# A graph layer on one core: half of the adjacency tiles loaded through ScalarE, the x^T copies given to VectorE, the weights to GpSimd

## The chip, the cores and the metric

The kernel runs on one core of a Trainium2 chip. The metric is the device time of one execution in microseconds; the kernel before took 76.39 us (median of three executions, 76.0 to 77.0).

## What is computed

x is 1354 x 128, the adjacency matrix `adj` 1354 x 1354 with entries 0 and 1, the three weights 128 x 128, all float32.

```python
A2 = A @ A
A3 = A2 @ A
f = (A @ x @ W1 + A2 @ x @ W2 + A3 @ x @ W3) / 3.0
out = layernorm(x + f)        # over the 128 features, eps 1e-5
```

## The kernel before

The products are nested from the inside (Horner): v0 = x W3, v1 = x W2 + A v0, v2 = x W1 + A v1, and x + A v2 / 3 is normalised. So A is used in three passes over the same tiles in SBUF, and is loaded once.

The 1354 rows are laid out as G = 4 groups of SPAN = 352 rows (the last one 298), and T = 11 tiles take 32 rows of each group. A tile of A (`a_nat[:, t]`) is filled by four DMAs, one for each group g of columns; each writes 32 partitions in rows of 352 elements, 1408 bytes (g = 3: 298). Tiles 9 and 10 have only three row groups.

A tile goes through three engines before TensorE can use it. VectorE turns it in 32 x 32 blocks (`turn_a(t)`, line 335), ScalarE copies the result into `a_t` (`store_at(t)`, line 261), TensorE multiplies it with the 11 tiles of a factor (line 521). `turn_a(t)` waits until all four DMAs of its tile have landed (`a_in[t]` at 64).

The factors are kept as a high and a low half, side by side. v0 is made at the start: TensorE transposes x (line 486), ScalarE copies x^T out of PSUM in three pieces (line 279), TensorE multiplies with W3 (line 495), ScalarE writes the high half (line 282), VectorE the low half (line 341). After each row tile of a pass VectorE adds up the result (line 353), ScalarE rounds it to the high half of the next factor (line 293) and GpSimd makes the low half (line 250).

The order of TensorE is the list `order`, worked out ahead: first x W2 for four tiles, then pass 0 tile by tile, with pieces of pass 1 of the first four row tiles behind each, then the rest of pass 1 and pass 2. The order is fixed: TensorE never takes later work while it waits for a tile. Every engine executes its own program in order, and its DMA issues stand in that order too.

SyncE issues two of the four loads of x (line 211) and then all 44 loads of A (line 216) with no wait between them. ScalarE issues the other two loads of x and W3 (lines 273, 274). GpSimd issues the last ten rows of x (`REST`, line 235), W1 and W2 (line 244) and the last ten rows of A (line 246).

Of the kernel before, what the change touches and what calls it, by code (L numbers as in the profile page):

```python
# [11 lines left out]
ACT = mybir.ActivationFunctionType  # L12
# [3 lines left out]
Q = 32  # L16
G = P // Q
EPS = 1e-5
LEAD = 2
WARM = 10  # L20
SLOTS = 4

# [4 lines left out]
def gnn_resnorm(nc: bass.Bass, x: bass.AP, adj: bass.AP, w1: bass.AP, w2: bass.AP, w3: bass.AP, out: bass.AP):  # L29
# [6 lines left out]
    N, F = x.shape  # L36
# [3 lines left out]
    TF = TAIL // Q  # L40
    REST = TAIL - TF * Q
    assert F == P and 0 < REST and TF < T

    with ExitStack() as ctx:  # L44
# [11 lines left out]
        x_sb = sb("x_sb", [P, T, F], F32)  # L56
        x_t = sb("x_t", [P, T, P], F32)
        w_sb = sb("w_sb", [P, 3, F], F32)
# [27 lines left out]
        XG = [(a, min(a + XB, T)) for a in range(0, T, XB)]  # L86
# [24 lines left out]
        for t in range(T):  # L111
# [26 lines left out]
        assert verdict < 3 * T - 1  # L138


        warm_ready, ident_ready, pads_ready, columns_ready, consts_ready = map(
            sem, ("warm_ready", "ident_ready", "pads_ready", "columns_ready", "consts_ready"))
        x_in, x_rest_in, w3_in, w12_in = map(sem, ("x_in", "x_rest_in", "w3_in", "w12_in"))
        a_rest_in = sem("a_rest_in")
        a_in = [sem(f"a_in{t}") for t in range(T)]
# [51 lines left out]
        def in_bank(ps, k):  # L197

            return ps[:, 0:k * P].rearrange("p (t n) -> p t n", n=P)
# [8 lines left out]
        @block.sync  # L208
        def _(sp):
            for dst, src in x_dmas[:G // 2]:  # L210
                sp.dma_start(dst, src).then_inc(x_in, 16)  # L211
            for t in range(T):
                tile = a_dmas(t)
                for g in (0, 2, 1, 3):
                    dst, src = tile[g]
                    sp.dma_start(dst, src).then_inc(a_in[t], 16)  # L216
            for need, dst, src in sp_out:
                sp.wait_ge(y_ready, need)
                sp.dma_start(dst, src).then_inc(sp_out_done, 16)
            sp.wait_ge(flag_ready, 1)  # L220
            general = sp.value_load(flag[0:1, 0:1], min_val=0, max_val=1)
            with sp.If(general > 0):
                sp.wait_ge(y_ready, 2 * T)
                for _, dst, src in sp_out + pool_out:
                    sp.dma_start(dst, src).then_inc(sp_out_done, 16)
                sp.wait_ge(sp_out_done, 16 * (2 * len(sp_out) + len(pool_out)))
            sp.wait_ge(sp_out_done, 16 * len(sp_out))
            sp.wait_ge(pool_out_done, 16 * len(pool_out))

        @block.gpsimd  # L230
        def _(pool):

            nc.gpsimd.memset(x_sb[(G - 1) * Q:, TF:, :], 0.0).then_inc(pads_ready, 1)
            pool.wait_ge(pads_ready, 1)
            pool.dma_start(x_sb[(G - 1) * Q:(G - 1) * Q + REST, TF, :], x[N - REST:N, :]).then_inc(x_rest_in, 16)
            nc.gpsimd.memset(ident[:], 0.0).then_inc(ident_ready, 1)
            pool.wait_ge(ident_ready, 1)
            nc.gpsimd.affine_select(out=ident[:], in_=ident[:], compare_op=ALU.not_equal, fill=1.0, base=0,
                                    pattern=[[-1, P]], channel_multiplier=1).then_inc(ident_ready, 1)
            pool.wait_ge(ident_ready, 2)  # L240
            nc.gpsimd.memset(a_nat[:, TF:, G - 1, :], 0.0).then_inc(pads_ready, 1)
            pool.wait_ge(pads_ready, 2)
            for i, w in enumerate((w1, w2)):
                pool.dma_start(w_sb[:, i, :], w).then_inc(w12_in, 16)
            for dst, src in a_rest:
                pool.dma_start(dst, src).then_inc(a_rest_in, 16)
            for n in range(2 * T):
                p, t = divmod(n, T)
                pool.wait_ge(high_ready, n + 1)
                nc.gpsimd.tensor_tensor(v[p + 1][:, t, 1, :], u_sb[:, n % SLOTS, :], v[p + 1][:, t, 0, :].bitcast(F32),  # L250
                                        ALU.subtract).then_inc(low_ready, 1)
            for need, dst, src in pool_out:
                pool.wait_ge(y_ready, need)
                pool.dma_start(dst, src).then_inc(pool_out_done, 16)  # L254

        @block.scalar
        def _(act):
            def store_at(t):

                act.wait_ge(at_turned, t + 1)  # L260
                nc.scalar.activation(a_t[:, t, :, :], a_turned[:, t % NT, :, :], ACT.Copy).then_inc(at_ready, 1)  # L261

            def check_low(k):

                if k:
                    act.wait_ge(lowsum_act, k)
                i = act_checks[k]
                nc.scalar.activation(low_out[:, :], low_words(i), ACT.Copy,  # L268
                                     accum_out=low_sum[:, i:i + 1]).then_inc(lowsum_act, 1)


            for dst, src in x_dmas[G // 2:]:
                act.dma_start(dst, src).then_inc(x_in, 16)
            act.dma_start(w_sb[:, 2, :], w3).then_inc(w3_in, 16)
            act.wait_ge(consts_ready, 1)
            nc.scalar.activation(std[:, 0:1], eps[:, :], ACT.Sqrt)
            for i, (a, b) in enumerate(XG):
                act.wait_ge(xt_done, i + 1)
                nc.scalar.activation(x_t[:, a:b, :], in_bank(xt_ps[i], b - a), ACT.Copy).then_inc(xt_ready, 1)
            for i, (a, b) in enumerate(XG):  # L280
                act.wait_ge(v0_done, i + 1)
                nc.scalar.activation(v[0][:, a:b, 0, :], in_bank(v0_ps[i], b - a), ACT.Copy).then_inc(v0_high, 1)
                if i == 0:
                    store_at(0)
            for t in range(1, LEAD):
                store_at(t)

            def high(n):
                p, t = divmod(n, T)
                act.wait_ge(sum_ready, n + 1)  # L290
                if p == 1:
                    act.wait_ge(mm_done, T)
                nc.scalar.activation(v[p + 1][:, t, 0, :], u_sb[:, n % SLOTS, :], ACT.Copy).then_inc(high_ready, 1)  # L293

            for n in range(2 * T):
                if 0 <= n - ACT_FROM < len(act_checks) - ACT_LAST:
                    check_low(n - ACT_FROM)
                if n + LEAD < T:
                    store_at(n + LEAD)
                high(n)  # L300

            def root(n):
                t = n % T
                act.wait_ge(mom_ready, n + 1)
                nc.scalar.activation(std[:, t:t + 1], moments[:, t, 1:2], ACT.Sqrt, bias=eps[:, :]).then_inc(std_ready, 1)  # L305

            for k in range(len(act_checks) - ACT_LAST, len(act_checks)):
                check_low(k)
            for t in range(T):
                root(t)  # L310
            act.wait_ge(flag_ready, 1)
            general = act.value_load(flag[0:1, 0:1], min_val=0, max_val=1)
            with act.If(general > 0):
                for t in range(T):
                    root(T + t)

        @block.vector
        def _(dve):
            nc.vector.memset(warm[:], 0.0).then_inc(warm_ready, 1)  # L319
            nc.vector.memset(eps[:], EPS).then_inc(consts_ready, 1)  # L320
            nc.vector.memset(ones[:], 1.0).then_inc(consts_ready, 1)

# [4 lines left out]
            def turn_a(t):  # L327
                dve.wait_ge(a_in[t], 16 * G)
                if t == TF:
                    dve.wait_ge(a_rest_in, 16 * len(a_rest))  # L330
                dve.wait_ge(pads_ready, 2)
                dve.wait_ge(columns_ready, 2)
                if t >= NT:
                    dve.wait_ge(at_ready, t - NT + 1)
                nc.vector.transpose(a_turned[:, t % NT, :, :].rearrange("p s (h r) -> p h s r", r=Q),  # L335
                                    a_nat[:, t, :, :].rearrange("p h (s c) -> p h s c", c=Q)).then_inc(at_turned, 1)

            turn_a(0)
            for i, (a, b) in enumerate(XG):
                dve.wait_ge(v0_high, i + 1)  # L340
                nc.vector.tensor_tensor(v[0][:, a:b, 1, :], in_bank(v0_ps[i], b - a), v[0][:, a:b, 0, :].bitcast(F32),
                                        ALU.subtract).then_inc(v0_ready, 1)
                if i == 0:
                    turn_a(1)
            for t in range(2, LEAD + 1):
                turn_a(t)

            def add_up(n):
# [125 lines left out]
        def _(pe):  # L474
# [2 lines left out]
            for i in range(WARM):  # L477
                nc.tensor.matmul(bank[4 + i % 4][:, :], warm[:, 0:P], warm[:, :], start=True, stop=True)  # L478
            pe.wait_ge(ident_ready, 2)
            pe.wait_ge(pads_ready, 1)  # L480
            pe.wait_ge(x_in, 16 * len(x_dmas))
            pe.wait_ge(x_rest_in, 16)

# [17 lines left out]
            for n, s0, s1 in order:  # L501
                p, t = divmod(n, T)
# [70 lines left out]
```

## Time and profile before

| | |
|---|---|
| three executions | 76.39 us median (76.0 to 77.0) |
| profiled execution, own time | 76.92 us |
| its span, first to last instruction | 75.3 us |
| mean granted clock of TensorE | 0.962 of full speed |
| TensorE busy | 60.2 us (80%) |
| VectorE busy | 49.5 us (66%) |
| ScalarE busy | 37.7 us (50%) |
| GpSimd busy | 17.4 us (23%) |
| HBM read | 8.22 MB |

Busy times are unions of the instructions' spans; DMA issues on a sequencer are not counted as busy. Shares of DMA are the time that packets took over 16 DMA engines, so that packets that overlap on an engine bring a share over 1. In rows of a timeline, the bracket at the end is the idle time of that engine just before the row and what ended it.

### The profile page before, as it was taken

Reading aid. Unit: us, or ns where it says so; the run is one execution under the profiler, and the core shown is the slowest. Engines: PE = TensorE matmul, PEld = TensorE weight load, DVE = VectorE, ACT = ScalarE, POOL = GpSimd, SP = SyncE. Lnnn points to the kernel's source line nnn. Section 1 sums busy time; section 2 is a strip of 40 time slices with the busy share of each in tenths; the row PEclk is TensorE's granted clock in tenths of the full one; section 3 lists DMA queues with packets and bytes.
Section 4 is the critical chain, followed back from the end, with each engine's and each line's share of the span. In section 5 each row is a group of like instructions: output and inputs, shape, how many; then the busy total and the mean of one; then the engine's idle time right before and its main releaser. Section 6 shows DMA issues by size and latency. Waiting matters only on the chain.

```text
span 75.3 us, 1311 instructions
## 1 busy us (share of the span) xinstructions
PE 60.2 (80%) x452; PEld 55.5 (74%) x452; DVE 49.5 (66%) x119; ACT 37.7 (50%) x76; POOL 17.4 (23%) x40
## 2 busy tenths in 40 slices
PE   3978938089998975579799999999999999996000
PEld 1327927089997964569799999999999999995000
DVE  2900290995875728769997639972499878868800
ACT  0704638157358443484889529996199331211300
POOL 5797000000220220202224204337420003003200
PEclk9999999956999999999999999999999999999985
DMA  0999999999999999993000000000000004005120
GB/s 6 289 245 242 232 223 239 256 253 253 253 255 259 249 255 253 265 256 95 1 0 9 4 0 0 0 4 0 0 9 0 0 0 103 1 0 134 50 64 29
DMA packets 9189, 9.01 MB, mean 120 GB/s; under 512 B 1090, under 2 KB 9118, under 8 KB 9182
## 3 DMA queue, kind: packets, MB, share of 16 engines
q1 hardware_dynamic: 8046, 8.22, 47.2%
q10 hardware_dynamic: 816, 0.39, 2.1%
q0 software_dynamic: 320, 0.31, 1.7%
q8 instruction: 4, 0.07, 0.3%
q14 instruction: 3, 0.02, 0.1%
HBM read 8.22 MB, written 0.69 MB: 118 GB/s over the span
## 4 chain that ended last, share of the span: by engine, by line
PE 40%; SPq 24%; DMA 17%; issue 6%; DVE 4%; ACT 2%; POOL 1%; POOLq 1%
PE bank L521 37%; SPq L216 23%; DMA a_nat<-in_adj_dram 17%; PE bank L510 3%; DVE a_turned L335 2%; ACT a_t L261 2%; SPq L211 1%; POOL out_dram L254 1%; POOLq L44 1%; DVE t_sb L385 0%; DVE y_sb L377 0%; DVE stats L397 0%; DVE moments L401 0%; PE bank L529 0%; DVE y_sb L392 0%
## 5 line engine op out<-in xcount | busy, mean ns | idle before, releaser
L521 PE MATMUL bank<-v_even,a_t 128*128 128x256 f32 x242 | 33.6, 295 | 5.6 <-ACT a_t L261 3.2
L521 PEld LDWEIGHTS bank<-v_even,a_t 128*128 128x128 f32 x242 | 31.1, 199 | 6.9 <-ACT a_t L261 4.2
L335 DVE STREAM_TRANSPOSE a_turned<-a_nat 128x1408 f32<-128x1408 f32 x11 | 18.1, 1644 | 12.9 <-DMA a_nat<-in_adj_dram 12.9
L261 ACT ACTIVATE a_t<-a_turned 128x1408 fp32r<-128x1408 f32 x11 | 15.2, 1379 | 13.3 <-DVE a_turned L335 13.3
L521 PE MATMUL bank<-v_odd,a_t 128*128 128x256 f32 x121 | 17.5, 288 | 0.0
L521 PEld LDWEIGHTS bank<-v_odd,a_t 128*128 128x128 f32 x121 | 15.6, 191 | 0.0
L250 POOL TENSOR_TENSOR v_odd<-u_sb,v_odd 128x128 fp32r<-128x128 f32 x11 | 5.1, 462 | 31.1 <-ACT v_odd L293 31.1
L353 DVE TENSOR_REDUCE u_sb<-bank 128x128 f32<-128x256 f32 x22 | 8.7, 405 | 5.2 <-PE bank L521 4.1
L268 ACT ACTIVATE low_out<-a_nat 128x704 bf16<-128x704 uint16 x12 | 9.3, 779 | 0.1
L510 PE MATMUL bank<-w_sb,x_t 128*128 128x128 f32 x44 | 7.6, 276 | 1.2 <-DMA w_sb<-in_L_gnn_W_dram 1.2
L358 DVE TENSOR_REDUCE low_sum<-a_nat 128x1 f32<-128x704 uint16 x10 | 8.6, 875 | 0.0
L305 ACT ACTIVATE std<-moments,eps 128x1 f32<-128x1 f32 x11 | 3.2, 293 | 9.1 <-DVE moments L401 9.1
L510 PEld LDWEIGHTS bank<-w_sb,x_t 128*128 128x128 f32 x44 | 6.3, 192 | 1.4 <-DMA w_sb<-in_L_gnn_W_dram 1.4
L250 POOL TENSOR_TENSOR v_even<-u_sb,v_even 128x128 fp32r<-128x128 f32 x11 | 5.0, 463 | 7.2 <-ACT v_even L293 7.2
L293 ACT ACTIVATE v_even<-u_sb 128x128 fp32r<-128x128 f32 x11 | 3.2, 304 | 3.8 <-DVE u_sb L353 3.7
L254 POOL DMA_DIRECT2D out_dram<-y_sb x3 | 1.7, 579 | 14.4 <-DVE y_sb L377 14.4
L478 PE MATMUL bank<-warm 128*128 128x512 bf16 x10 | 4.1, 589 | 1.2 <-DVE warm L319 1.2
L385 DVE SCALAR_TENSOR_TENSOR t_sb<-bank,x_sb 128x128 f32<-128x128 f32 x11 | 3.2, 289 | 1.9 <-PE bank L521 1.9
L478 PEld LDWEIGHTS bank<-warm 128*128 128x128 bf16 x10 | 1.3, 143 | 3.4 <-issue 2.2
L293 ACT ACTIVATE v_odd<-u_sb 128x128 fp32r<-128x128 f32 x11 | 3.3, 296 | 1.1 <-DVE u_sb L353 0.9
L377 DVE TENSOR_SCALAR y_sb<-y_sb,moments,rstd 128x128 f32<-128x128 f32 x11 | 3.6, 323 | 0.1
L392 DVE SCALAR_TENSOR_TENSOR y_sb<-bank,t_sb 128x128 f32<-128x128 f32 x11 | 3.0, 276 | 0.0
(33 smaller groups left out, 31.7 us busy)
## 6 DMA issues: line engine op xcount, KB each, us to landing
a_nat<-in_adj_dram SPq DMA_DIRECT2D x27, 176.0 KB, 9.3
a_nat<-in_adj_dram SPq DMA_DIRECT2D x9, 149.0 KB, 9.8
a_nat<-in_adj_dram SPq DMA_DIRECT2D x6, 132.0 KB, 9.8
x_sb<-in_x_dram SPq DMA_DIRECT2D x2, 176.0 KB, 3.6
out_dram<-y_sb SPq DMA_DIRECT2D x5, 64.0 KB
out_dram<-y_sb SPq DMA_DIRECT2D x5, 48.0 KB
a_nat<-in_adj_dram SPq DMA_DIRECT2D x2, 111.8 KB, 10.4
x_sb<-in_x_dram ACTq DMA_DIRECT2D x1, 176.0 KB, 3.4
```

Source lines behind the costliest of these rows:

```text
L216: sp.dma_start(dst, src).then_inc(a_in[t], 16)
L250: nc.gpsimd.tensor_tensor(v[p + 1][:, t, 1, :], u_sb[:, n % SLOTS, :], v[p + 1][:, t, 0, :].bitcast(F32), ALU.subtract).then_inc(low_ready, 1)
L261: nc.scalar.activation(a_t[:, t, :, :], a_turned[:, t % NT, :, :], ACT.Copy).then_inc(at_ready, 1)
L268: nc.scalar.activation(low_out[:, :], low_words(i), ACT.Copy, accum_out=low_sum[:, i:i + 1]).then_inc(lowsum_act, 1)
L293: nc.scalar.activation(v[p + 1][:, t, 0, :], u_sb[:, n % SLOTS, :], ACT.Copy).then_inc(high_ready, 1)
L335: nc.vector.transpose(a_turned[:, t % NT, :, :].rearrange("p s (h r) -> p h s r", r=Q), a_nat[:, t, :, :].rearrange("p h (s c) -> p h s c" ...
L353: nc.vector.tensor_reduce(u_sb[:, n % SLOTS, :], bank[bank_of(n)][:, 0:2 * F].rearrange("p (h f) -> p f h", h=2), AX.X, ALU.add).then_inc( ...
L358: nc.vector.tensor_reduce(low_sum[:, i:i + 1], low_words(i), AX.X, ALU.max).then_inc(lowsum_dve, 1)
L377: nc.vector.tensor_scalar(y_sb[:, t, :], y_sb[:, t, :], moments[:, t, 0:1], rstd[:, t:t + 1], ALU.subtract, ALU.mult).then_inc(y_ready, 1)
L478: nc.tensor.matmul(bank[4 + i % 4][:, :], warm[:, 0:P], warm[:, :], start=True, stop=True)
L510: nc.tensor.matmul(ps[:, 0:F], x_t[:, t, :], w_sb[:, 1 - p, :], start=True, stop=False, skip_group_check=True)
L521: mm = nc.tensor.matmul(ps, a_t[:, t, s, :], v[p][:, s, :, :].rearrange("p h f -> p (h f)"), start=(p == 2 and s == 0), stop=(s == T - 1), ...
```

## The change

Three edits to the opening of the program, up to the first tiles of A.

1. Loads. For tiles 0 to 6 (`SHARED = 7`) groups 0 and 1 of A are issued by SyncE and groups 2 and 3 by ScalarE, in four places of ScalarE's program; from tile 7 on SyncE issues all four. W3 goes from ScalarE to GpSimd, where it is the first instruction; W2 is now issued ahead of W1. The last ten rows of x go from GpSimd to SyncE, between x and A; the clearing of the padding behind them goes from GpSimd to VectorE.
2. x^T is copied out of PSUM by VectorE instead of ScalarE.
3. The three pieces of the high half of v0 stand together on ScalarE, ahead of `store_at(0)`, and the three pieces of the low half together on VectorE, between `turn_a(0)` and `turn_a(1)`.

```diff
         def _(sp):
             for dst, src in x_dmas[:G // 2]:
                 sp.dma_start(dst, src).then_inc(x_in, 16)
+            sp.wait_ge(x_pad_ready, 1)
+            sp.dma_start(x_sb[(G - 1) * Q:(G - 1) * Q + REST, TF, :], x[N - REST:N, :]).then_inc(x_rest_in, 16)
             for t in range(T):
                 tile = a_dmas(t)
-                for g in (0, 2, 1, 3):
+                for g in (0, 1) if t < SHARED else (0, 2, 1, 3):
...
         def _(pool):
-            nc.gpsimd.memset(x_sb[(G - 1) * Q:, TF:, :], 0.0).then_inc(pads_ready, 1)
-            pool.wait_ge(pads_ready, 1)
-            pool.dma_start(x_sb[(G - 1) * Q:(G - 1) * Q + REST, TF, :], x[N - REST:N, :]).then_inc(x_rest_in, 16)
+            pool.dma_start(w_sb[:, 2, :], w3).then_inc(w3_in, 16)
...
-            for i, w in enumerate((w1, w2)):
+            for i, w in ((1, w2), (0, w1)):
...
+            def load_right(a, b):
+
+                for t in range(a, b):
+                    for dst, src in a_dmas(t)[G // 2:]:
+                        act.dma_start(dst, src).then_inc(a_in[t], 16)
+
             for dst, src in x_dmas[G // 2:]:
                 act.dma_start(dst, src).then_inc(x_in, 16)
-            act.dma_start(w_sb[:, 2, :], w3).then_inc(w3_in, 16)
+            load_right(0, 3)
             act.wait_ge(consts_ready, 1)
             nc.scalar.activation(std[:, 0:1], eps[:, :], ACT.Sqrt)
-            for i, (a, b) in enumerate(XG):
-                act.wait_ge(xt_done, i + 1)
-                nc.scalar.activation(x_t[:, a:b, :], in_bank(xt_ps[i], b - a), ACT.Copy).then_inc(xt_ready, 1)
+            load_right(3, 5)
             for i, (a, b) in enumerate(XG):
                 act.wait_ge(v0_done, i + 1)
                 nc.scalar.activation(v[0][:, a:b, 0, :], in_bank(v0_ps[i], b - a), ACT.Copy).then_inc(v0_high, 1)
-                if i == 0:
-                    store_at(0)
+            store_at(0)
+            load_right(5, 6)
             for t in range(1, LEAD):
                 store_at(t)
+            load_right(6, SHARED)
...
         def _(dve):
             nc.vector.memset(warm[:], 0.0).then_inc(warm_ready, 1)
+            nc.vector.memset(x_sb[(G - 1) * Q:, TF:, :], 0.0).then_inc(x_pad_ready, 1)
...
+            for i, (a, b) in enumerate(XG):
+                dve.wait_ge(xt_done, i + 1)
+                nc.vector.tensor_copy(x_t[:, a:b, :], in_bank(xt_ps[i], b - a)).then_inc(xt_ready, 1)
             turn_a(0)
             for i, (a, b) in enumerate(XG):
                 dve.wait_ge(v0_high, i + 1)
...
-                if i == 0:
-                    turn_a(1)
-            for t in range(2, LEAD + 1):
+            for t in range(1, LEAD + 1):
                 turn_a(t)
```

ScalarE's program from its first DMA to the first copy of a tile, before:

```order
L273 DMA x_sb<-in_x_dram 32x11x128
L273 DMA x_sb<-in_x_dram 32x9x128
L274 DMA w_sb<-in_L_gnn_W_dram 128x128
L276 ACT_TABLE_LOAD
L276 ACTIVATE std<-eps 128x1
L279 ACTIVATE x_t<-bank 128x512 x2
L279 ACTIVATE x_t<-bank 128x384
L282 ACTIVATE v_even<-bank 128x4x128
L261 ACTIVATE a_t<-a_turned 128x1408
```

ScalarE's program in the changed kernel, from the table load to the last right half; ahead of it stand the same two loads of x and six loads of A (tiles 0 to 2, groups 2 and 3):

```order
L283 ACT_TABLE_LOAD
L283 ACTIVATE std<-eps 128x1
L277 DMA a_nat<-in_adj_dram 32x4x352
L277 DMA a_nat<-in_adj_dram 32x4x298
L277 DMA a_nat<-in_adj_dram 32x4x352
L277 DMA a_nat<-in_adj_dram 32x4x298
L287 ACTIVATE v_even<-bank 128x4x128 x2
L287 ACTIVATE v_even<-bank 128x3x128
L262 ACTIVATE a_t<-a_turned 128x1408
L277 DMA a_nat<-in_adj_dram 32x4x352
L277 DMA a_nat<-in_adj_dram 32x4x298
L262 ACTIVATE a_t<-a_turned 128x1408
```

The x^T copies have left ScalarE; the loads of tiles 3 and 4 stand ahead of v0, those of tile 5 behind the first copy into `a_t`, those of tile 6 behind the second (the row after the last one shown).

VectorE's program from its last clearing to the third turned tile, before and then in the changed kernel:

```order
L325 MEMSET a_nat 32x2x3x54
L335 STREAM_TRANSPOSE a_turned<-a_nat 128x4x11x32
L341 TENSOR_TENSOR v_even<-bank,v_even 128x4x128
L335 STREAM_TRANSPOSE a_turned<-a_nat 128x4x11x32
L341 TENSOR_TENSOR v_even<-bank,v_even 128x4x128
L341 TENSOR_TENSOR v_even<-bank,v_even 128x3x128
L335 STREAM_TRANSPOSE a_turned<-a_nat 128x4x11x32
```

```order
L332 MEMSET a_nat 32x2x3x54
L347 COPY x_t<-bank 128x512 x2
L347 COPY x_t<-bank 128x384
L342 STREAM_TRANSPOSE a_turned<-a_nat 128x4x11x32
L351 TENSOR_TENSOR v_even<-bank,v_even 128x4x128 x2
L351 TENSOR_TENSOR v_even<-bank,v_even 128x3x128
L342 STREAM_TRANSPOSE a_turned<-a_nat 128x4x11x32 x2
```

The second and third piece of v0's low half stood behind the turning of tile 1 and now stand ahead of it; three copies have come in ahead of tile 0.

## Rows read from the trace of the kernel before

**Rows 1.** Page, 40 slices of 1.9 us: DMA rate.
```profile
GB/s 6 289 245 242 232 223 239 256 253 253 253 255 259 249 255 253 265 256 95 1 0 9 4 0 0 0 4 0 0 9 0 0 0 103 1 0 134 50 64 29
```

**Rows 2.** Chain that ended last, in order of time: start us, us, what.
```profile
20.59 12.58 DMA a_nat<-in_adj_dram
...
33.19 1.66 DVE a_turned L335
...
34.87 1.39 ACT a_t L261
...
36.30 2.06 PE bank L521 x15
```

**Rows 3.** Waits: engine and line, waited for: us in total, times, longest.
```profile
DVE a_turned L335 <- DMA a_nat<-in_adj_dram: 12.9, 8, 5.2
...
PE bank L521 <- ACT a_t L261: 3.2, 5, 1.6
...
PE bank L521 <- DVE v_even L341: 2.3, 1, 2.3
```

**Rows 4.** Page, DMA issues: count, KB each, median us to landing.
```profile
a_nat<-in_adj_dram SPq DMA_DIRECT2D x27, 176.0 KB, 9.3
a_nat<-in_adj_dram SPq DMA_DIRECT2D x9, 149.0 KB, 9.8
...
w_sb<-in_L_gnn_W_dram POOLq DMA_DIRECT2D x2, 64.0 KB, 6.6
```

**Rows 5.** Stretches: engines' busy us (instructions), granted clock, DMA share, GB/s.
```profile
4.00:5.00 1.00, 1.00 (x4) 0.30 (x2) 0.00 (x0) 0.00 (x0) 1.00 (x3) 1.00 1.21 266
5.00:6.00 1.00, 0.28 (x3) 0.06 (x1) 0.00 (x0) 0.00 (x0) 1.00 (x2) 1.00 1.08 226
...
9.00:10.00 1.00, 1.00 (x10) 0.89 (x8) 1.00 (x1) 0.15 (x1) 0.00 (x0) 1.00 1.06 208
...
20.00:22.00 2.00, 2.00 (x17) 1.87 (x16) 1.22 (x3) 1.58 (x2) 0.24 (x1) 1.00 1.09 252
...
28.00:30.00 2.00, 1.26 (x11) 1.07 (x9) 1.74 (x2) 0.54 (x1) 0.00 (x0) 1.00 1.10 257
```

**Rows 6.** DMA queues from 3 to 5 us: packets, MB, share of 16 engines.
```profile
DMA packets 1038, 0.59 MB, mean 293 GB/s; under 512 B 88, under 2 KB 1038, under 8 KB 1038
...
q1 hardware_dynamic: 509, 0.34, 67.4%
q10 hardware_dynamic: 497, 0.24, 49.6%
```

**Rows 7.** Timeline of the opening: start us, us, engine, line, what, idle before.
```profile
1.69 14.76 SPq L216 DMA_DIRECT2D a_nat<-in_adj_dram  x28
1.73 0.48 ACTq L274 DMA_DIRECT2D w_sb<-in_L_gnn_W_dram  x1
...
5.98 1.39 PE L486 MATMUL bank<-ident,x_sb 128*128 128x128 f32 x11 [0.71 <-DMA x_sb<-in_x_dram]
6.64 1.47 ACT L279 ACTIVATE x_t<-bank 128x512 f32<-128x512 f32 x3 [2.90 <-PE bank L486]
...
8.88 1.65 DVE L335 STREAM_TRANSPOSE a_turned<-a_nat 128x1408 f32<-128x1408 f32 x1 [5.21 <-DMA a_nat<-in_adj_dram]
10.45 0.65 DVE L341 TENSOR_TENSOR v_even<-bank,v_even 128x512 fp32r<-128x512 f32 x1
...
13.00 1.65 DVE L335 STREAM_TRANSPOSE a_turned<-a_nat 128x1408 f32<-128x1408 f32 x1 [1.90 <-DMA a_nat<-in_adj_dram]
14.57 1.12 DVE L341 TENSOR_TENSOR v_even<-bank,v_even 128x512 fp32r<-128x512 f32 x2
```

**Rows 8.** Timeline: VectorE turns tiles 3, 5 and 6 of A.
```profile
18.43 1.65 DVE L335 STREAM_TRANSPOSE a_turned<-a_nat 128x1408 f32<-128x1408 f32 x1 [0.78 <-DMA a_nat<-in_adj_dram]
...
23.88 1.65 DVE L335 STREAM_TRANSPOSE a_turned<-a_nat 128x1408 f32<-128x1408 f32 x1 [0.77 <-DMA a_nat<-in_adj_dram]
...
27.78 1.65 DVE L335 STREAM_TRANSPOSE a_turned<-a_nat 128x1408 f32<-128x1408 f32 x1 [1.94 <-DMA a_nat<-in_adj_dram]
```

More of the change, by code:

```diff
@@ L21 @@
 SLOTS = 4
+SHARED = 7
 def gnn_resnorm(nc: bass.Bass, x: bass.AP, adj: bass.AP, w1: bass.AP, w2: bass.AP, w3: bass.AP, out: bass.AP):
@@ L138, in gnn_resnorm @@
         assert verdict < 3 * T - 1
-        warm_ready, ident_ready, pads_ready, columns_ready, consts_ready = map(
-            sem, ("warm_ready", "ident_ready", "pads_ready", "columns_ready", "consts_ready"))
+        warm_ready, ident_ready, x_pad_ready, pads_ready, columns_ready, consts_ready = map(
+            sem, ("warm_ready", "ident_ready", "x_pad_ready", "pads_ready", "columns_ready", "consts_ready"))
         x_in, x_rest_in, w3_in, w12_in = map(sem, ("x_in", "x_rest_in", "w3_in", "w12_in"))
@@ L241, in _ @@
             nc.gpsimd.memset(a_nat[:, TF:, G - 1, :], 0.0).then_inc(pads_ready, 1)
-            pool.wait_ge(pads_ready, 2)
-            for i, w in enumerate((w1, w2)):
+            for i, w in ((1, w2), (0, w1)):
                 pool.dma_start(w_sb[:, i, :], w).then_inc(w12_in, 16)
+            pool.wait_ge(pads_ready, 1)
             for dst, src in a_rest:
@@ L330, in turn_a @@
                     dve.wait_ge(a_rest_in, 16 * len(a_rest))
-                dve.wait_ge(pads_ready, 2)
+                dve.wait_ge(pads_ready, 1)
                 dve.wait_ge(columns_ready, 2)
@@ L479, in _ @@
             pe.wait_ge(ident_ready, 2)
-            pe.wait_ge(pads_ready, 1)
+            pe.wait_ge(x_pad_ready, 1)
             pe.wait_ge(x_in, 16 * len(x_dmas))
```

## The prediction

> **What bounds the kernel now.** I read the chain that ended last first. Walked back from the end, it lies on TensorE without a gap from 36.30 us on; ahead of that stand ScalarE's copy of tile 8 (1.39 us), VectorE's turning of it (1.66 us, from 33.19) and a DMA of A that was issued at 20.59 and landed at 33.16 [rows 2]. So the kernel has two halves. Up to 33.2 us it waits for A, and from 36.3 us TensorE works off what is left. The end lies at tile 8's landing plus 75.3 - 33.16 = 42.1 us.
>
> Is anything else late in the first half? In the waits, VectorE's turning stood still for A's DMAs 8 times, 12.9 us together, and TensorE waited five times, 3.2 us, for a copied tile [rows 3]. The timeline says the same tile by tile: tiles 1, 3, 5 and 6 are turned in the moment their DMA lands (idle of 0.77 to 1.94 us that the DMA ended), at 13.00, 18.43, 23.88 and 27.78 us [rows 7, 8]. Between tiles 3 and 5 that is (23.88 - 18.43) / 2 = 2.73 us a tile. (Tile 6 took 3.90 us, 1.2 more, once; I build nothing on it and leave it in.)
>
> And what limits the DMAs? Not their issue. SyncE needs about half a microsecond for one (28 in 14.76 us), while a load needs 9.3 us from issue to landing [rows 4, 7]; the one of tile 8 waited 12.58 us [rows 2]. A queue that is so far ahead is never empty. The stretches show DMA engines with a share of 1.09 and 1.10 and 252 and 257 GB/s in mid stream [rows 5], and the page's slices stay between 249 and 265 GB/s from 13 to 34 us [rows 1]. A full tile is 3 x 176.0 + 149.0 = 677 KB [rows 4], 0.693 MB; at 255 GB/s that takes 2.72 us, which is the 2.73 us above. A's rate sets the first half.
>
> **The change part by part.** *The opening.* The ten rows of x leave GpSimd; at best TensorE's transposes lose their wait of 0.71 us [rows 7]. x^T goes to VectorE: on ScalarE three copies took 1.47 us; VectorE's nearest row on the same banks is 0.65 us for a subtraction of 512 columns [rows 7], so 0.5 to 2.0 us for the three, and I take 1.8. VectorE was idle for 5.21 us ahead of tile 0 [rows 7], so this is hidden. Without that cover it would put tile 0 back by at most 1.8 us.
>
> v0's low half: before, its last two pieces (1.12 us) stood behind the turning of tile 1, and TensorE waited 2.3 us for them [rows 3, 7]. Now tile 0 is turned from about 8.9 to 10.5 us, and three pieces (0.65 + 1.12 = 1.77 us) end at about 12.3 us instead of 15.7. That wait of 2.3 us goes. What is late next? Tile 1, whose turning starts at its landing, 13.00; with 1.65 us on VectorE and 1.39 on ScalarE, TensorE gets it at 16.0. Then tile 2, and so on: each tile is given to TensorE 3.1 us after its landing. TensorE's order is fixed, so time won in tile 0 can't be spent on later work. It becomes a wait for tile 1. All of the opening's gains, 0.7 + 2.3 us, end there: 0 at the end.
>
> *ScalarE's issues.* Fourteen loads of A come in, W3 goes. At 0.48 us each [rows 7] that is 6.7 us of ScalarE's time: six by about 4.6 us, four more behind table load and root by about 8 us, when v0's first bank is due. ScalarE loses no work there, since the 1.47 us of x^T have left it. Tile 5's pair follows `store_at(0)`, at about 12 us, tile 6's follows `store_at(1)`, at about 16 us. ScalarE's queue then holds ten half tiles of 0.325 to 0.360 MB; at half of 255 GB/s they last until about 5.5 + 5 x 2.72 = 19 us, so tile 5's loads are queued 7 us early and tile 6's 3 us before the queue would run dry. Should ScalarE's two issues (1 us) stand ahead of a copy of a tile, the cover is the idle time ahead of each tile. Behind tile 6 ScalarE issues nothing more.
>
> *SyncE's issues.* One is added (ten rows of x, with a wait for VectorE's clearing that is over by 1.3 us), 14 go. A's start on that queue is put back by half a microsecond, behind x in that queue. With the backlog above, that costs 0.
>
> *W on GpSimd.* The same 64 KB on another queue. W1 and W2 took 6.6 us there from issue to landing [rows 4]; W3, issued at about 0.5 us, would be in at 7.1, when TensorE first has a piece of x^T in SBUF (about 7 us). A microsecond more is hidden too: v0 would be whole at 13.3 us, and tile 0 (11 multiplications, under 2 us) would still end ahead of tile 1's 16.0.
>
> *The rate with two queues.* This is the term that decides. Seven tiles, 4.85 MB, now come through two queues together, 19.0 us at 255 GB/s. The bytes are the same; the rate is not shown by any row for two queues that both carry A. The nearest rows are those where x came from ScalarE's queue (q10) beside x and A on SyncE's (q1): 293 GB/s from 3 to 5 us, mostly x, with its shorter rows [rows 6]; 266 GB/s from 4 to 5, then 226 [rows 5]. Bounds: at 293 GB/s the 4.85 MB take 16.6 us, 2.4 less; at 226 they take 21.5 us, 2.5 more. What tells for the middle: the share rises to 1.21 from 4 to 5 us, yet the rate is only 4% over that of one queue at 1.09 [rows 5]. Packets overlap more and each gets slower, which looks like engines that are full already. I take 255 GB/s, 0 change.
>
> Here the Trainium skill speaks against the change. "DMA: Bandwidth & Descriptors", section "Issuing engines are not separate DMA queues", says that loads from several engines run on the same 16 DMA engines and interleave, and that this saves only the issuer's time. By that rule the term is 0; by the rows above it lies between -2.4 and +2.5 us. The mid-stream rows agree with it so far; no run here shows A on two queues.
>
> The sum, against the profiled execution's own 76.92 us: opening 0, issues 0, rate 0, so 76.92 us again. That execution lies 0.5 us above the median of the runs shown, 76.39, and I forecast for the median: 76.4 us.
>
> **The rivals.** *Two queues carry A faster.* For it: 293 and 266 GB/s, a share of 1.21 [rows 5, 6]. Against it: x's packets are 512 bytes and A's 1408, and 255 GB/s has the engines' share over 1 already. At 293 GB/s A lands 2.4 us earlier, 74.0 us. TensorE can follow, since its waits for tiles are 3.2 us in all [rows 3]; that is also the floor, 73.2 us. Faster by 2% (1.5 us) needs the 4.85 MB in 17.5 us, 277 GB/s.
>
> *Two queues get into each other's way.* For it: 226 GB/s from 5 to 6 us, where the tails of several queues lie, and 208 GB/s from 9 to 10, where GpSimd's W1 and W2 come in [rows 5]. Against it: GpSimd was issuing from 5 to 6 us (busy 1.00) [rows 5], and its own transfers are as good a cause; and in mid stream the DMAs of SyncE's queue alternate among the four groups just as the two queues now would. At 226 GB/s tile 8 lands 2.5 us later, 78.9 us. It decides below 4.85 MB / 20.5 us = 236 GB/s.
>
> *ScalarE's halves come late.* If its queue runs dry ahead of tiles 5 or 6, SyncE's queue moves on to later tiles; no bytes are lost, tile 8 lands as before, and only a delay that outlasts TensorE's wait for tile 6 and the waits after it shows. That needs tile 6's second half over 3 us late. Priced at 1 us beyond that cover: 77.4 us, and 78.4 if it is 2.
>
> **How the numbers follow.** No change, 0.58, between 75.4 and 77.4 us by a rate within 5% of 255 GB/s. Faster rate, 0.20, around 74.4 us. Mutual slowing, 0.18, around 78.4 us. Late halves, 0.04. The range from 74.2 to 78.5 us takes in the middle case and most of the other two, and leaves about 1 in 10 on either side. 2% is about what a measurement of this kernel can tell from no change; faster by over 2% is the second case, 0.20, slower the third and fourth, 0.22, and 0.58 lies between.
>
> **What would show it.** TensorE should start tile 0 with no wait for v0 and then idle for about 2 us ahead of tile 1. The GB/s of the slices from 6 to 24 us should read about 250; 275 or more, or 235 or less, is one of the first two rivals. VectorE should turn tile 8 at about 33.2 us, started by a DMA; each microsecond by which this moves should move the end by as much. If tile 8 comes at the same time and the end moves by over 1 us, my reading of the second half is wrong. If ScalarE's queue was dry, tile 5 or 6 is turned late while tiles 7 and 8 follow at once.

## The result and the profile after

The changed kernel takes 71.47 us (median; 70.96 to 71.89), 0.9375 of the kernel before (95% interval 0.932 to 0.943). Ratios here and below compare the faster executions of either kernel alone, so they need not be the quotient of the medians given; one execution of the kernel before, of 117.23 us, is left out. The forecast was 76.4 us, with a range from 74.2 to 78.5; the time lies below the range, and below the floor of 73.2 us that I gave for the rival "two queues carry A faster".

| | before | after |
|---|---|---|
| profiled execution | 76.92 us | 71.58 us |
| span | 75.3 us | 69.7 us |
| tile 8 of A turned at | 33.19 us | 27.89 us |
| TensorE begins tile 8 at | 36.30 us | 31.00 us |

The page's rate in 40 slices, of the changed kernel (slices of 1.7 us), answers to [rows 1]:

```profile
GB/s 0 279 257 263 322 306 339 371 364 302 314 298 231 249 251 263 275 41 0 14 0 0 0 0 5 0 0 0 9 0 0 0 12 101 0 0 148 51 67 32
```

It rises to 371 GB/s, which the rate before never came near, and falls back to 231 to 275 from the thirteenth slice on. The chain that ended last still goes through tile 8, as in [rows 2], 5.3 us earlier at each step from the landing on:

```profile
15.79 12.07 DMA a_nat<-in_adj_dram
27.89 1.66 DVE a_turned L342
29.57 1.39 ACT a_t L262
...
31.00 2.06 PE bank L529 x15
```

From tile 8 to the end of the span it is 69.7 - 31.0 = 38.7 us, before 75.3 - 36.3 = 39.0. So all of the gain, but 0.3 us, stands ahead of tile 8, whose landing came 5.3 us earlier. The stretches of the changed kernel (columns as in [rows 5]) show the rate in six parts of the stream:

```profile
12.00:15.00 3.00, 2.05 (x18) 1.86 (x17) 2.80 (x5) 1.98 (x4) 0.00 (x0) 1.00 1.07 368
15.90:16.60 0.70, 0.18 (x1) 0.18 (x2) 0.70 (x2) 0.55 (x2) 0.00 (x0) 1.00 1.11 229
18.50:19.20 0.70, 0.70 (x8) 0.70 (x7) 0.70 (x2) 0.70 (x1) 0.13 (x1) 1.00 1.13 225
19.20:20.00 0.80, 0.80 (x9) 0.80 (x8) 0.80 (x1) 0.75 (x2) 0.00 (x0) 1.00 1.06 224
...
21.00:22.20 1.20, 1.20 (x12) 1.20 (x11) 1.20 (x2) 0.81 (x2) 0.31 (x1) 1.00 1.12 219
23.00:29.00 6.00, 6.00 (x53) 6.00 (x52) 5.03 (x5) 3.99 (x6) 1.34 (x3) 1.00 1.08 258
```

While both queues carry their halves of a tile it is 368 GB/s. From 23 us on SyncE's queue is alone and has 258 GB/s, the rate of before. But there are stretches in between with 219 to 229 GB/s, less than one queue has with its old order of groups. The share of the DMA engines is 1.07 at 368 GB/s and 1.12 at 219. So a share over 1, which I had read as "engines that are full already", says nothing of how much more they could carry.

These low stretches gave the theory that the experiments test. The four groups of a tile lie in partitions 0 to 31, 32 to 63, 64 to 95 and 96 to 127. In the changed kernel SyncE writes the lower 64 and ScalarE the upper 64 until tile 6. **Queues:** two queues carry more than one, whatever they load. **Halves:** the rate depends on whether both halves of the partitions are being written at one time; the second queue is only the means of keeping it so.

The Trainium skill has this as a rule: "SBUF — State Buffer", section "Door 1: The DMA port swizzle (why `[64,N]` ≈ `[32,N]`)", says that DMA bandwidth depends on how many of SBUF's 16 ports the partitions reach, and that partitions 0 to 63 all lie on eight of them and 64 to 127 on the other eight. From its 436 GB/s for all ports an estimate for one half is 218 GB/s. The rows with 219 and 225 come near it; the 368 GB/s stay well below the 436.

Counting the packets of each queue (how, is told at the split by tiles below) says what the two queues were writing in the four low stretches. Two of them fit "halves". From 18.5 to 19.2 us SyncE's queue was alone (121 packets against 2), in group 1 of tile 6. From 21.0 to 22.2 us SyncE's queue had first group 2 of tile 7 and ScalarE's group 3 of tile 6, both in the upper half. The other two don't fit as they stand: from 15.9 to 16.6 and from 19.2 to 20.0 us both queues moved about as many packets (67 and 52, 72 and 66), into opposite halves. Just ahead of each, SyncE's queue had moved most of the packets (124 and 40 from 15.4 to 15.9 us, 121 and 2 from 18.5 to 19.2). The reverse occurs too: from 18.0 to 18.5 us SyncE's queue moved 138 of 165 packets, and the rate was still 375 GB/s. So the rate seems to follow the halves by about half a microsecond. What stands behind this delay no run shows.

### The profile page after: what moved, and what is told of

It is laid out like the page before. It is cut to its first block, busy times and chain, and to the rows that moved or that the text cites. A ratio compares the mean times of both kernels' runs of the same rounds, so it can differ in the third digit from the quotient of the medians.

```text
span 69.7 us, 1311 instructions
## 1 busy us (share of the span) xinstructions
PE 59.7 (86%) x452; PEld 55.7 (80%) x452; DVE 51.4 (74%) x123; ACT 36.4 (52%) x73; POOL 17.0 (24%) x39
## 4 chain that ended last, share of the span: by engine, by line
PE 43%; SPq 20%; DMA 17%; issue 6%; DVE 4%; ACT 2%; POOL 1%; POOLq 1%
PE bank L529 40%; SPq L219 18%; DMA a_nat<-in_adj_dram 17%; PE bank L518 3%; DVE a_turned L342 2%; ACT a_t L262 2%; SPq L212 1%; POOL out_dram L255 1%; POOLq L45 1%; SPq L214 1%; DVE t_sb L393 0%; DVE y_sb L385 0%; DVE stats L405 0%; DVE moments L409 0%; PE bank L537 0%
## 5 line engine op out<-in xcount | busy, mean ns | idle before, releaser
L529 PE MATMUL bank<-v_even,a_t 128*128 128x256 f32 x242 | 32.1, 287 | 1.9 <-ACT a_t L262 1.9
L529 PEld LDWEIGHTS bank<-v_even,a_t 128*128 128x128 f32 x242 | 29.8, 191 | 2.5 <-ACT a_t L262 2.5
L529 PE MATMUL bank<-v_odd,a_t 128*128 128x256 f32 x121 | 17.5, 288 | 0.0
L347 DVE COPY x_t<-bank 128x512 f32<-128x512 f32 (+1 forms) x3 | 1.9, 647 | 3.6 <-PE bank L494 3.6
L287 ACT ACTIVATE v_even<-bank 128x512 fp32r<-128x512 f32 (+1 forms) x3 | 1.7, 561 | 4.5 <-PE bank L503 4.5
```

The lines of the kernel that those rows point to most:

```text
L529: mm = nc.tensor.matmul(ps, a_t[:, t, s, :], v[p][:, s, :, :].rearrange("p h f -> p (h f)"), start=(p == 2 and s == 0), stop=(s == T - 1), ...
```

## The experiments

**All of A on one queue, in two orders.** The first run puts A back on SyncE's queue in the changed kernel (groups in the order 0, 2, 1, 3) and leaves the other edits in; the second differs from it only in the order.

```diff
-SHARED = 7
+SHARED = 0
...
-            load_right(0, 3)
...
-            load_right(3, 5)
...
-            load_right(5, 6)
...
-            load_right(6, SHARED)
```

The second run has this beside:

```diff
-                for g in (0, 1) if t < SHARED else (0, 2, 1, 3):
+                for g in (0, 1, 2, 3):
```

> The changed kernel with all of A back on SyncE's queue, groups in the order 0, 2, 1, 3; the opening edits stay. Two theories of the higher rate: 'queues' (two queues carry more than one, whatever they load) and 'halves' (the rate depends on the partitions written at one time; groups 0 and 1 lie in partitions 0 to 63, 2 and 3 in 64 to 127, and the rate is full while both halves are being written). Both expect this kernel back at the rate of before, about 255 GB/s, tile 8 turned at about 33 us and 76.4 us (75.9 to 76.9), a ratio of 1.00 to the kernel before. A third, that the opening edits brought the gain, expects 71.5 us.

Measured: 76.85 us (75.62 to 77.32), ratio 1.043 (1.003 to 1.083). The kernel before ran from 72.7 to 77.3 us in this group, so the interval is wide; a gain it excludes. Tile 8 was turned at 33.01 us, about as before.

> As the kernel with all of A on SyncE's queue, but the groups of a tile in the order 0, 1, 2, 3, so that two loads into the lower 64 partitions follow each other, then two into the upper. 'Queues' expects no difference from the order 0, 2, 1, 3: about 255 GB/s, 76.4 us. 'Halves' expects a lower rate, 210 to 235 GB/s, since the DMA engines are seldom in different halves: A is 7.33 MB, 28.7 us at 255 GB/s and 32.6 us at 225, so 79 to 82 us.

Measured: 78.59 us (77.97 to 79.07), ratio 1.073 (1.052 to 1.095). Stretches of the order 0, 2, 1, 3, then of 0, 1, 2, 3:

```profile
12.00:14.00 2.00, 1.57 (x11) 1.37 (x11) 1.65 (x1) 0.28 (x1) 0.00 (x0) 1.00 1.08 249
14.00:16.00 2.00, 0.56 (x2) 0.56 (x3) 0.85 (x1) 1.38 (x1) 0.00 (x0) 0.80 1.09 253
...
20.00:22.00 2.00, 1.97 (x17) 1.76 (x16) 1.31 (x1) 1.18 (x2) 0.46 (x1) 1.00 1.09 245
```

```profile
12.00:14.00 2.00, 1.56 (x11) 1.37 (x11) 0.86 (x3) 0.39 (x1) 0.00 (x0) 1.00 1.09 228
14.00:16.00 2.00, 0.01 (x1) 0.00 (x0) 1.28 (x1) 0.68 (x1) 0.00 (x0) 0.84 1.11 232
...
20.00:22.00 2.00, 2.00 (x11) 2.00 (x11) 1.27 (x2) 1.00 (x1) 0.08 (x1) 0.50 1.09 229
```

With the same queue and the same loads, the order alone moves the rate from about 249 to about 230 GB/s, and the median time by 1.7 us (all executions of the one lie below all of the other). That is less than I expected; the time came out 0.4 us under my range of 79 to 82. And the other edits of the change, without the second queue, brought no gain.

**Two queues, split by tiles.** SyncE loads tiles 0, 2, 4, 6 and ScalarE 1, 3, 5, 7; the second run differs from the first only in ScalarE's groups, (2, 3, 0, 1) in the last line shown. ScalarE issues the loads of this list in four places, as it did before with `load_right`.

```diff
-SHARED = 7
+SHARED = 8
...
                 tile = a_dmas(t)
-                for g in (0, 1) if t < SHARED else (0, 2, 1, 3):
+                if t < SHARED and t % 2:
+                    continue
+                for g in (0, 1, 2, 3) if t < SHARED else (0, 2, 1, 3):
...
+            odd = [(t, a_dmas(t)[g]) for t in range(1, SHARED, 2) for g in (0, 1, 2, 3)]
...
```

> The changed kernel with two queues, but split by tiles: SyncE loads tiles 0, 2, 4, 6 and ScalarE 1, 3, 5, 7, both with the groups in the order 0, 1, 2, 3 (from tile 8 on SyncE alone). The two queues now mostly write the same half of the partitions at one time. 'Queues' expects 350 to 370 GB/s from 12 to 18 us as in the changed kernel, and about 72 us. 'Halves' expects 210 to 260 GB/s there, and 76 to 80 us.

Measured: 79.88 us (two executions, 78.65 and 81.11; the profile is of the second).

```profile
11.00:12.00 1.00, 0.33 (x3) 0.33 (x3) 0.00 (x0) 0.02 (x1) 0.00 (x0) 1.00 1.12 285
13.00:14.00 1.00, 0.00 (x0) 0.00 (x0) 0.66 (x1) 0.00 (x0) 0.00 (x0) 1.00 1.09 207
16.00:17.00 1.00, 0.55 (x2) 0.55 (x3) 1.00 (x3) 0.40 (x1) 0.00 (x0) 0.50 1.12 206
```

The packet counts (see the next run) put both queues into the lower half from 13 to 14 us and into the upper half from 16 to 17 us: 207 and 206 GB/s, less than one queue in the old order. From 11 to 12 us ScalarE's queue was in group 0 and SyncE's for most of the time still in group 3, so in opposite halves: 285. In stretches of 2 us from 12 to 18 us the rate was 225 to 246 GB/s, where "queues" expected 350 to 370. "Queues" falls here.

> The same split by tiles, with ScalarE's groups in the order 2, 3, 0, 1 while SyncE keeps 0, 1, 2, 3: the same two queues and the same loads, in opposite halves. Both theories expect about 350 GB/s from 12 to 18 us as long as the two queues stay in step, and 71.5 to 73.5 us; 'queues' expects no difference from the run with equal orders, 'halves' 4 us or more less than that.

Measured: 76.60 us (both executions), ratio 1.049 (1.025 to 1.073). That is 2.0 us under the faster execution with equal orders (78.65), where I expected 4 or more, and not the 71.5 to 73.5 I expected. Its stretches, and the packets that each queue had started by 21 us (q1 is SyncE's, q10 ScalarE's):

```profile
13.00:14.00 1.00, 0.02 (x1) 0.00 (x0) 1.00 (x1) 0.00 (x0) 0.00 (x0) 1.00 1.07 236
14.00:15.50 1.50, 0.00 (x0) 0.00 (x0) 1.50 (x3) 0.93 (x1) 0.00 (x0) 1.00 1.08 312
20.50:22.00 1.50, 1.50 (x9) 1.50 (x9) 0.98 (x2) 1.22 (x3) 0.46 (x1) 0.50 1.09 211
```

```profile
q1 hardware_dynamic: 2625, 2.63, 50.2%
q10 hardware_dynamic: 2279, 2.26, 43.7%
```

The condition "as long as the two queues stay in step" failed. A full load is 144 packets here (128 of data, 16 small ones), and ahead of A stand 756 on SyncE's queue and 672 on ScalarE's. So at 21 us SyncE's queue is at load (2625 - 756) / 144 = 13.0, between groups 0 and 1 of its fourth tile, and ScalarE's at (2279 - 672) / 144 = 11.2, in the last load of its third tile, which is group 1. Both write the lower half: 211 GB/s. The same count at 15 us (1794 and 1791 packets) gives loads 7.2 and 7.8: group 3 on SyncE, group 1 on ScalarE, opposite halves, 312 GB/s. At 13 us they give 5.7 and 6.2, both in the lower half: the row with 236.

Two things kept the queues out of step. They were about half a load apart, so that they met in one half part of the time; from 12 to 17 us the mean rate was 286 GB/s. And from 17.5 to 19.0 us ScalarE's queue moved 25 packets and SyncE's 313, although ScalarE had begun to issue its next three loads at 14.58 us; what they waited for isn't shown.

**Two queues that go to and fro.** The split by groups, but 0 and 2 on SyncE, 1 and 3 on ScalarE:

```diff
-                for g in (0, 1) if t < SHARED else (0, 2, 1, 3):
+                for g in (0, 2) if t < SHARED else (0, 2, 1, 3):
...
-                    for dst, src in a_dmas(t)[G // 2:]:
+                    for dst, src in a_dmas(t)[1::2]:
```

> The changed kernel with SyncE loading groups 0 and 2 and ScalarE 1 and 3 of the first seven tiles: the same number of loads on the same two queues at the same places, but each queue goes to and fro between the halves. 'Queues' would expect no difference: 370 GB/s and 71.5 us. 'Halves' expects a rate that depends on the phase of the two queues: in step they meet in the same half, half a load apart they meet half of the time. 230 to 300 GB/s from 12 to 18 us, 73 to 77 us.

Measured, beside the changed kernel once more (next run): 75.37 us (74.99 to 75.72), ratio 0.988 (0.978 to 0.999).

```profile
12.00:14.00 2.00, 1.60 (x13) 1.38 (x11) 1.56 (x3) 0.53 (x1) 0.00 (x0) 1.00 1.09 269
14.00:16.00 2.00, 0.16 (x2) 0.00 (x0) 1.37 (x2) 1.36 (x1) 0.00 (x0) 1.00 1.10 246
```

> The changed kernel once more, beside the others of this group: 71 to 72 us. It gives the spread of the changed kernel; the kernel before spread from 72.7 to 77.3 us in the last group. 'Halves' expects a small spread here, since each queue stays in its own half of the partitions until tile 6, whatever the phase of the two; for one queue it depends on how far the 16 DMA engines have drifted apart.

Measured: 71.39 us (70.53 to 72.18), ratio 0.931 (0.916 to 0.947). So the two kernels have the same number of loads on the same queues at the same places; they differ in which groups go where, and by 4 us. This is the most direct test, and it decides for "halves" against "queues". One thing it leaves open: in every run a group is both 32 partitions of SBUF and a stripe of columns of `adj`, so no run parts the place that is written from the place that is read. That it is the partitions is argued, not shown. And the small spread that I expected of "halves" didn't come: 1.65 us here, 1.55 us for the kernel before in the same group (75.81 to 77.36).

**The split alone.** The kernel before with nothing but the split (`load_right` as in the change):

```diff
-                for g in (0, 2, 1, 3):
+                for g in (0, 1) if t < SHARED else (0, 2, 1, 3):
...
             act.dma_start(w_sb[:, 2, :], w3).then_inc(w3_in, 16)
+            load_right(0, 3)
...
             nc.scalar.activation(std[:, 0:1], eps[:, :], ACT.Sqrt)
+            load_right(3, 5)
...
+            load_right(5, 6)
             for t in range(1, LEAD):
                 store_at(t)
+            load_right(6, SHARED)
```

> The kernel before with only the split of the loads (groups 0, 1 from SyncE and 2, 3 from ScalarE up to tile 6); x^T, W3, the last rows of x and the two halves of v0 stay as before. A should come as in the changed kernel, 340 GB/s or more from 12 to 18 us, tile 8 turned at about 28 to 29 us. The prediction's step that the opening edits bring nothing was made for a late A; with A early TensorE becomes the bound, and v0's last pieces behind tile 1 should cost up to 2 us: 72 to 74 us. If the opening edits are worth nothing even now, 71.5 us.

Measured: 70.58 us (70.23 to 71.43), ratio 0.923 (0.911 to 0.934). The interval overlaps that of the changed kernel, so the other edits bring no gain that can be measured, with A early as with A late. I had expected them to be worth up to 2 us now. The waits of TensorE say why not, and VectorE's timeline shows tile 1:

```profile
PE bank L497 <- DMA x_sb<-in_x_dram: 0.7, 1, 0.7
PE bank L532 <- DVE v_even L352: 0.7, 1, 0.7
```

```profile
11.97 1.65 DVE L346 STREAM_TRANSPOSE a_turned<-a_nat 128x1408 f32<-128x1408 f32 x1
13.54 1.12 DVE L352 TENSOR_TENSOR v_even<-bank,v_even 128x512 fp32r<-128x512 f32 x2
```

With an early tile 1 the old order turns it at 11.97 us, and v0's last pieces then hold TensorE up for only 0.7 us. In the changed kernel the three pieces of v0 come first and tile 1 is turned at 13.32:

```profile
12.25 1.16 DVE L351 TENSOR_TENSOR v_even<-bank,v_even 128x512 fp32r<-128x512 f32 x2 [0.20 <-ACT v_even L287]
13.32 3.16 DVE L342 STREAM_TRANSPOSE a_turned<-a_nat 128x1408 f32<-128x1408 f32 x2
```

**All right halves on ScalarE.** In the changed kernel SyncE's queue is alone after tile 6, and it goes to and fro there. This version never leaves it alone:

```diff
-WARM = 10
+WARM = 13
...
-SHARED = 7
+SHARED = 11
...
-            load_right(3, 5)
+            load_right(3, 7)
...
-            load_right(5, 6)
+            load_right(7, 9)
...
-            load_right(6, SHARED)
+            load_right(9, SHARED)
```

> The changed kernel with groups 2 and 3 of all eleven tiles on ScalarE, those of tiles 5 and 6 moved up ahead of v0 (ScalarE waits there 4 us for TensorE), 7 and 8 behind the first copy of a tile, 9 and 10 behind the second, and 13 instead of 10 warming multiplications. 'Halves' expects no stretch of 210 to 260 GB/s after 7 us, so that A ends at about 26 us instead of 31. TensorE is the bound by then (it waits 0.2 us for tiles after 17 us), so the gain is small: 70 to 71.3 us. If ScalarE's issues hold up its copies, 72 us or more.

Measured: 70.24 us (70.08 to 70.36), ratio 0.921 (0.913 to 0.929), the fastest version, level with one below. Its rate and TensorE's waits:

```profile
GB/s 0 272 265 277 321 290 339 368 369 370 372 370 369 370 370 102 2 0 14 0 0 0 5 0 0 0 0 10 0 0 0 0 29 86 0 0 161 46 67 32
```

```profile
PE bank L529 <- ACT a_t L262: 2.0, 2, 1.0
```

368 to 372 GB/s without a dip, A is in by about 26 us, and TensorE waits for no tile after the first two. The gain over the changed kernel, 1.1 us, is small, as TensorE is the bound; over the split alone (70.58) it is 0.3 us, within the spread. Two things differ from the changed kernel here, the loads and the warming multiplications.

**The opening of the changed kernel.** Two runs, one with the third edit undone, one with three more warming multiplications (`WARM = 13` for 10). The first:

```diff
-            store_at(0)
+                if i == 0:
+                    store_at(0)
...
+                if i == 0:
+                    turn_a(1)
-            for t in range(1, LEAD + 1):
+            for t in range(2, LEAD + 1):
```

> The changed kernel with only its third edit undone: tile 0's copy stands again behind the first piece of v0's high half, and the turning of tile 1 behind the first piece of the low half. The split of the loads alone took 70.6 us, the changed kernel 71.4, so one of its opening edits costs 0.8 us. Theory 'order': v0's three low pieces now stand ahead of tile 1, which has landed a microsecond before; undone, tile 1 is turned at about 12 us instead of 13.3 and the kernel takes 70.4 to 70.9 us. Theory 'moves': x^T on VectorE, x's last rows on SyncE and W3 on GpSimd cost it; then this one stays at 71.2 to 71.6 us.

Measured: 71.16 us (70.44 to 71.44), ratio 0.941 (0.928 to 0.953): the two theories aren't told apart, since the changed kernel's own spread is larger than what lies between them.

> The changed kernel with 13 instead of 10 warming multiplications. In the changed kernel's trace the transposes of x took 423 ns each against 275 before and the multiplications with W3 324 against 279, with a granted clock of 1.00 in both. If a full TensorE from 6.5 us on is worth what these rows say (1.2 us on the transposes, 0.7 on v0), tile 0 and tile 1 come about 1 to 1.5 us earlier and the kernel takes 70.0 to 70.8 us. If the opening doesn't bound it, 71.4.

Measured: 71.27 us (71.18 to 71.49), ratio 0.944 (0.934 to 0.954): no gain either, though the transposes were faster. The transposes of x, in the changed kernel and then with 13 warming multiplications:

```profile
L494 PE MATMUL bank<-ident,x_sb 128*128 128x128 f32 x11 | 2.6, 423 | 0.8 <-DMA x_sb<-in_x_dram 0.8
```

```profile
L494 PE MATMUL bank<-ident,x_sb 128*128 128x128 f32 x11 | 1.5, 284 | 0.0
```

That this comes from the three multiplications isn't shown: in the changed kernel's second trace, with ten, the transposes took 320 ns, and in the run with the third edit undone 277. With 13 TensorE begins tile 2 at 17.66 us instead of 18.65 (17.45 in that second trace). But it waits for tiles 7 and 8, which one queue brings:

```profile
17.66 1.56 PE L529 MATMUL bank<-v_even,a_t 128*128 128x256 f32 x11
...
28.28 1.57 PE L529 MATMUL bank<-v_even,a_t 128*128 128x256 f32 x11 [0.50 <-ACT a_t L262]
```

So in the changed kernel two bounds lie close together: the opening up to tile 2, and the tail of A on one queue. Its own two traces say so as well: tile 2 began 1.2 us earlier in the second, and the executions took 71.58 and 71.30 us. A better opening alone gave nothing back; the run with all right halves on ScalarE took both. The tail alone was not run.

**Both together with the old order of v0.** The version of 70.24 us with the third edit undone, and the kernel before with the split for all tiles (right halves of tiles 0 to 5 ahead of x^T, 6 and 7 ahead of `store_at(1)`, the rest behind) and 13 warming multiplications:

> The kernel with all right halves on ScalarE, 13 warming multiplications (70.24 us), and the order of v0 as in the kernel before. TensorE waited 2.0 us for the copies of tiles 0 and 1 there and not at all after that. With tile 1 turned before v0's last pieces I expect 69.3 to 70.0 us; if v0's last pieces are then what TensorE waits for, 70.2.

Measured: 70.24 us (69.95 to 70.83), ratio 0.930 (0.919 to 0.940). No gain. In its profile, which is of the slowest of the four executions (70.83), the granted clock stood at 0.50 in this stretch (the lower level, 1.2 of 2.4 GHz), after TensorE had waited 0.6 and 1.2 us ahead of it:

```profile
15.00:17.00 2.00, 2.00 (x11) 2.00 (x11) 2.00 (x3) 0.75 (x1) 0.00 (x0) 0.50 1.07 366
```

The other three executions, with a mean clock of 0.99, took 69.95 to 70.30 us, so this stretch isn't why there is no gain. TensorE's wait of 1.2 us was for v0's last low pieces, the case for which I had named 70.2.

> The kernel before with the loads split for all eleven tiles (groups 2 and 3 of tiles 0 to 5 issued ahead of x^T on ScalarE, the rest behind the first two copies of tiles) and 13 warming multiplications; every other opening edit left out. If x^T on VectorE and the moved loads bring nothing, it is level with its counterpart in the changed kernel's form, 69.3 to 70.0 us; if ScalarE with x^T and 22 issues is too full in the opening, 70.3 to 71 us.

Measured: 70.89 us (70.63 to 71.06), ratio 0.940 (0.930 to 0.950), in the second of the two cases I had named: TensorE waited 1.0 us for ScalarE's copies of x^T there. The split alone, with one queue at the tail, had 70.58.

## Why the prediction was wrong

*What bounds the kernel* was right: A's landing up to tile 8, TensorE after that. Tile 8 came 5.3 us earlier and the end came 5.6 us earlier.

*The rate with two queues* is the step that failed, the term of which I had said that it decides. I took 255 GB/s and no change, with -2.4 and +2.5 us as bounds. The rate was 368 GB/s while both queues were full, and tile 8 landed 5.3 us earlier, twice the bound. Three things were wrong in it. The upper bound of 293 GB/s came from a stretch that held x and the start of A, where other transfers ran; it was a rate that had been seen, not a limit, and as the mean of two microseconds it hid the first of them:

```profile
3.00:4.00 1.00, 1.00 (x4) 0.33 (x3) 0.65 (x2) 0.73 (x2) 0.69 (x2) 1.00 1.17 319
```

Here SyncE's queue wrote x into the lower 64 partitions and ScalarE's into the upper, at 319 GB/s, with 512-byte rows. I took the share of 1.09 for a sign of full engines; at 368 GB/s it is 1.07. And of the Trainium skill I used the rule that issuers share the same 16 DMA engines ("DMA: Bandwidth & Descriptors", section "Issuing engines are not separate DMA queues"). The runs bear that rule out as far as it goes: two queues on the same half carry 206 GB/s, no more than one. Its other half, that issuing from several engines saves the issuer's time alone, the runs contradict: 368 GB/s against about 250. I looked at how many loads are under way and not at which partitions they write, which the change's own words ("groups 0, 1" and "2, 3") state. My sentence that SyncE's loads "alternate among the four groups just as the two queues now would" shows where this went wrong: one queue has the halves mostly one after the other (about 250 GB/s), two pinned queues have them side by side.

The rival "two queues carry A faster", with a chance of 0.20, had the direction, and the sign that I had named for it, slices of 275 GB/s or more, was there. It had neither the size nor the cause: as the runs with both queues in one half show, a second queue by itself isn't enough.

*The floor* of 73.2 us was wrong too. I had subtracted TensorE's five waits of 3.2 us. In the kernel before, the weight loads' waits for the same five copies add up to more:

```profile
PEld bank L521 <- ACT a_t L261: 4.2, 5, 1.8
```

The starts say which of the two to go by. Tiles 3 and 8 on TensorE before, then tiles 3, 7 and 8 after:

```profile
21.54 1.58 PE L521 MATMUL bank<-v_even,a_t 128*128 128x256 f32 x11
...
36.30 1.58 PE L521 MATMUL bank<-v_even,a_t 128*128 128x256 f32 x11 [0.41 <-ACT a_t L261]
```

```profile
20.41 1.48 PE L529 MATMUL bank<-v_even,a_t 128*128 128x256 f32 x11
...
28.53 1.56 PE L529 MATMUL bank<-v_even,a_t 128*128 128x256 f32 x11
...
31.00 1.58 PE L529 MATMUL bank<-v_even,a_t 128*128 128x256 f32 x11 [0.21 <-ACT a_t L262]
```

Between tiles 3 and 8 TensorE took 14.76 us before and 10.59 after, 4.2 less. The other 1.1 us it had won by tile 3. The pitch of 2.03 us from tile 3 to 7, (28.53 - 20.41) / 4, is TensorE's own, against A's 2.73. A floor should have been made from such a pitch.

*The opening brings nothing* came out right, but not for one of my reasons. The run with one queue has the opening's edits and no gain. With an early A I would have had to ask again, as the run with the split alone made me do: there, too, they bring nothing measurable. Three pieces of the step were wrong. The move of x's last ten rows to SyncE's queue did not take away the wait ahead of the transposes: TensorE waited 0.8 us for just that load, where [rows 7] had 0.71, and the transposes began at 6.48 us instead of 5.98. Nor were the copies of x^T on VectorE hidden: tile 0 was turned at 9.58 us, right behind the third copy and with no wait for its load, where the load had set it at 8.88 before. And tile 1 was not late next: v0's low half was, at 13.3 us, since tile 1 came sooner than 13.00.

```profile
DVE a_turned L342 <- DMA a_nat<-in_adj_dram: 1.4, 3, 0.7
...
PE bank L494 <- DMA x_sb<-in_x_dram: 0.8, 1, 0.8
```

The first of these rows answers to [rows 3]: VectorE's wait for A fell from 12.9 to 1.4 us.

*ScalarE's issues* were costed for a rate of 255 GB/s, and I found its queue covered by 3 to 7 us. At 368 GB/s it empties sooner. The rival "late halves" was at work in the profiled execution: from 18.5 to 19.2 us SyncE's queue moved 121 packets and ScalarE's 2, though tile 6's right half had been issued from 14.99 us on. It cost little. In the changed kernel's second trace the same issues came at 13.80 us, the rate stayed at 359 GB/s or more from 15 to 20 us, and the time was 71.30 us instead of 71.58. (The "ten half tiles" of that step are ten loads, five half tiles; its sum used five.)

## What to carry to other kernels

Ask of a load which partitions it writes, and which other loads are under way at that time; a stream that went through 32 partitions at a time ran here at 55 to 70% of what the same loads reached when the lower and the upper 64 partitions were filled side by side. Pinning each queue to one half keeps it so as long as neither queue runs dry; queues that alternate have to stay in step as well, and here they didn't. And when a bound is lifted, the floor is the next engine's own pitch rather than the sum of its waits, and edits that brought nothing under the old bound have to be costed again.

## What the runs showed of the hardware

Loads of A, most of them with 1408 bytes a row, ran at 206 to 225 GB/s in the stretches shown in which what was under way wrote only one half of the partitions (one queue or two), at 228 to 232 with one queue that puts two loads into each half in turn, at about 250 with one queue that alternates between the halves load by load, and at 368 to 372 GB/s with a queue on each half. In the changed kernel's first trace the rate seemed to follow a change of halves by about half a microsecond: 375 GB/s from 18.0 to 18.5 us, when SyncE's queue already moved 138 of 165 packets, and 225 after that. The DMA share was 1.05 to 1.13 in all of them.

TensorE's transposes at the start took 423 ns each in three traces (the changed kernel, the split alone, the split by tiles with opposite orders), 320 in the changed kernel's second trace and 272 to 284 in the others, with a granted clock of 1.00 in the rows of all. The wait ahead of them doesn't sort them: 0.7 us and 423 ns with the split alone, 1.1 us and 275 ns with the queues that go to and fro. What makes the difference is open.

Open: from 4 to 6 us the mean rate is 238 to 248 GB/s in all versions with the split, though both queues are loading. GpSimd issues its loads then, and no run took them away. Whether the partitions or the columns of `adj` make the halves is open, as said. Not tried either: single loads that span both halves, which might reach the same rate with one queue.
